# Unread products on TensorE over the drain, and the expert map turned one step later

### What is the reference?

```python
h = _layernorm(x) * (1 + ca) + sa
x = x + ga * attention(h)
h = _layernorm(x) * (1 + cb) + sb
logits = h @ router_w
e = argmax(logits); weight = softmax(logits)[e]
hid = gelu(h @ w1[e] + b1[e])          # exact gelu, F = 256
x = x + gb * weight * (hid @ w2[e] + b2[e])
```

### Which lines change?

`EARLY` goes from 12 to 14. In the last iteration and in the drain TensorE gets more products that nothing reads (`keep_busy`), and the last rank comes before its loads of expert numbers. VectorE counts the map at the end of the drain instead of after tile 2's output. TensorE turns the map at the end of tile step 9 instead of at its start, and VectorE takes it at step 10 instead of 9. ScalarE copies the w1 of tiles 2 to 5, which VectorE copied before.

```diff
@@ -51,12 +51,13 @@
 TURNS = NT // SLOTS
 
 
-EARLY = 12
+EARLY = 14
 EARLY_AT = 24
 EARLY_STEP = 2
 MAP_AT = EARLY_AT - 7
 PRIMED = 4
 FIRST = 2
+W1_BY_ACT = range(2, 6)
 LATE = 3
 
 AT_W1, AT_W2, AT_OUT = 2, 4, 5
@@ -443,6 +444,7 @@
         x_turned = sem("x_turned")
         x_t_ready = sem("x_t_ready")
         w1_ready = sem("w1_ready")
+        w1_copied = sem("w1_copied")
         hid_done = sem("hid_done")
         hid_ready = sem("hid_ready")
         y_done = sem("y_done")
@@ -809,6 +811,11 @@
                 need(act, hid_done, j - BUFS + 1)
                 act.copy(x_t[:, j % BUFS, :], turned[j % 2]).then_inc(x_t_ready, 1)
 
+            experts = []
+
+            def copy_w1(j):
+                act.copy(w1_e[:, j % BUFS, :], w1x_s[:, ds(experts[j], 1), :].rearrange("p o f -> p (o f)")).then_inc(w1_copied, 1)
+
             def gelu(n):
                 act.wait_ge(hid_done, n + 1)
 
@@ -825,12 +832,19 @@
                 copy_x(1)
                 take_att(last)
                 act.activation(table_first[:, 0:2], ident_s[:, 0:2], ACT.Gelu)
-                for n in range(FIRST):
-                    gelu(n)
+                gelu(0)
+                act.wait_ge(early_known, 32)
+                act.wait_ge(w_moe_loaded, 16 * LOADS_MOE)
+                experts.extend(load_many(act, expert_now, 0, W1_BY_ACT.stop, 0, E - 1))
+                copy_w1(2)
+                copy_w1(3)
+                gelu(1)
                 act.activation(table_first[:, 2:4], ident_s[:, 0:2], ACT.Exp)
                 router_exp(group_of(B - 2))
                 copy_x(2)
                 copy_x(3)
+                copy_w1(4)
+                copy_w1(5)
                 router_exp(group_of(B - 1))
                 act.activation(table_first[:, 4:6], ident_s[:, 0:2], ACT.Gelu)
 
@@ -944,12 +958,21 @@
                     last = pe.matmul(to, opt_t[:, t * P:t * P + P], w_gated[:, :], start=False, stop=True, skip_group_check=True)
                 last.then_inc(projected, 1)
 
-            def turn_h2(b):
-                pe.wait_ge(h2_ready, b.done())
-
+            def keep_busy(to, n):
+
+                heads = to.shape[1] // L
+                for _ in range(n):
+                    pe.matmul(to, before_s[:, :], k_stack[(B - 1) % 2][:, 0:heads, :], start=True, stop=True)
+
+            def h2_room(b):
                 pe.wait_ge(qk_ready, b.done(4))
                 if not b.ago(-4).there():
                     need(pe, counted, b.n - PAIRED)
+
+            def turn_h2(b):
+                pe.wait_ge(h2_ready, b.done())
+
+                h2_room(b)
                 for t in range(LT):
                     last = pe.transpose(h2_turn[:, t * P:t * P + P], rows[b.slot(RING_ROWS)][:, t, H2:H2 + D], ident_s[:, :])
                 last.then_inc(h2_turned, 1)
@@ -1014,7 +1037,12 @@
                 score(b, 5)
                 if b.ago(1).there():
                     turn_att(b.ago(1))
+                if b.n == B - 1:
+                    h2_room(b.ago(2))
+                    keep_busy(h2_turn, 3)
                 score(b, 6)
+                if b.n == B - 1:
+                    keep_busy(h2_turn, 3)
                 if b.ago(2).there():
                     turn_h2(b.ago(2))
                 score(b, 7)
@@ -1045,7 +1073,10 @@
 
             def expand(n):
                 pe.wait_ge(x_t_ready, n + 1)
-                pe.wait_ge(w1_ready, n + 1)
+                if n in W1_BY_ACT:
+                    pe.wait_ge(w1_copied, n + 1 - W1_BY_ACT.start)
+                else:
+                    pe.wait_ge(w1_ready, n + 1 - len(W1_BY_ACT) * (n >= W1_BY_ACT.stop))
 
                 need(pe, hid_ready, n - 1)
                 for f in range(FH):
@@ -1067,8 +1098,6 @@
                     if j == EARLY:
                         pe.wait_ge(map_ready, 1)
                     load_experts(j, min(SLOTS, NT - j))
-                if j == MAP_TURNED:
-                    turn_map()
                 if in_range(j):
                     turn_tile(j)
                 if PRIMED <= j - AT_W1 < NT:
@@ -1077,11 +1106,8 @@
                     contract(j - AT_W2 + 1)
                 elif j > 2 * PRIMED:
                     contract(j - AT_W2)
-
-            def keep_busy(c, n):
-
-                for _ in range(n):
-                    pe.matmul(scores[:, c, 0:2 * L], before_s[:, :], k_stack[(B - 1) % 2][:, 0:2, :], start=True, stop=True)
+                if j == MAP_TURNED:
+                    turn_map()
 
             def drain():
                 last = Batch(B - 1)
@@ -1091,18 +1117,18 @@
                 turn_tile(0)
                 turn_tile(1)
                 pe.wait_ge(exped, PAIRS * B - 1)
-                keep_busy(2, 1)
+                keep_busy(scores[:, 2, 0:2 * L], 3)
                 pe.wait_ge(early_known, 32)
                 pe.wait_ge(w_moe_loaded, 16 * LOADS_MOE)
                 expand(0)
                 pe.wait_ge(exped, PAIRS * B)
-                keep_busy(0, 1)
+                keep_busy(scores[:, 0, 0:2 * L], 3)
                 turn_att(last)
-                keep_busy(0, 2)
+                keep_busy(scores[:, 0, 0:2 * L], 2)
                 project_v(last)
-                keep_busy(0, 2)
+                keep_busy(scores[:, 0, 0:2 * L], 2)
                 turn_h2(last.ago(1))
-                keep_busy(0, 1)
+                keep_busy(scores[:, 0, 0:2 * L], 1)
                 project_out(last)
                 load_experts(0, PRIMED)
                 expand(1)
@@ -1110,17 +1136,20 @@
                 route(last.ago(1))
                 turn_tile(2)
                 contract(1)
+                keep_busy(scores[:, 2, 0:2 * L], 2)
                 rank(group_of(B - 2), B - 1)
                 turn_tile(3)
-                keep_busy(2, 2)
+                keep_busy(scores[:, 2, 0:2 * L], 2)
                 turn_h2(last)
                 expand(2)
+                keep_busy(scores[:, 2, 2 * L:4 * L], 2)
                 route(last)
                 expand(3)
+                pe.wait_ge(y_biased, 1)
+                keep_busy(scores[:, 0, 0:2 * L], 3)
+                rank(group_of(B - 1), B)
+                keep_busy(scores[:, 0, 0:2 * L], 4)
                 load_experts(PRIMED, EARLY - PRIMED)
-                pe.wait_ge(y_biased, 1)
-                keep_busy(0, 4)
-                rank(group_of(B - 1), B)
 
             over_batches(iteration, drain)
 
@@ -1696,16 +1725,14 @@
             def tile(j, s, turn):
                 if map_reload(j):
                     load_experts(j, min(SLOTS, NT - j))
-                if j == MAP_TURNED:
+                if j == MAP_TURNED + 1:
                     take_map()
                 n = j - AT_W2
                 if n < FIRST:
-                    fetch_w1(j)
+                    pass
                 elif n <= PRIMED:
                     whole_y(n)
                     fetch_w1(j)
-                    if n == FIRST:
-                        map_counts()
                 else:
                     if in_range(n):
                         bias_y(n)
@@ -1749,8 +1776,6 @@
                 weigh_values(last)
                 take_h2(norm)
                 weigh_rows(last.ago(2))
-                for j in range(FIRST, PRIMED):
-                    fetch_w1(j)
                 residual(last)
                 stats_x2(last)
                 means(False, True)
@@ -1781,6 +1806,7 @@
                 own_place(other)
                 note_place(other)
                 weigh_rows(last)
+                map_counts()
                 load_experts(PRIMED, EARLY - PRIMED)
 
             over_batches(iteration, drain)
```

### What does the profiler show before the change?

How to read it: one execution, slowest core, us unless ns; L and a number is a source line. 1 busy time by engine, 2 the same in 40 slices (tenths; PEclk the granted TensorE clock), 3 DMA queues, 4 the chain that set the end, 5 groups by cost and what they waited for, 6 DMA issues and landing times.

```text
span 626.6 us, 11856 instructions
## 1 busy us (share of the span) xinstructions
PE 478.7 (76%) x2529; PEld 267.4 (43%) x2531; DVE 557.6 (89%) x1430; ACT 543.4 (87%) x2310; POOL 497.4 (79%) x655
## 2 busy tenths in 40 slices
PE   5457877877787887787887877887876878988870
PEld 2123433433333443333433433333433568978760
DVE  5899999999999999999999999999999777877770
ACT  2599999999999999999999999999999646766650
POOL 4466777988889998989898989889977664777774
PEclk9555567566556556656556566556555568999995
DMA  6365554555554445544545556655553125677640
GB/s 192 103 184 148 135 136 127 154 146 151 147 159 150 148 148 149 142 144 140 144 136 143 151 156 172 182 169 157 148 160 106 50 90 176 203 190 202 187 126 1
DMA packets 75433, 91.66 MB, mean 146 GB/s; under 512 B 12926, under 2 KB 59044, under 8 KB 75360
## 3 DMA queue, kind: packets, MB, share of 16 engines
q1 hardware_dynamic: 66826, 72.93, 43.2%
q0 software_dynamic: 6560, 16.83, 7.2%
q10 hardware_dynamic: 1976, 1.15, 0.7%
HBM read 58.41 MB, written 33.29 MB: 146 GB/s over the span
## 4 chain that ended last, share of the span: by engine, by line
ACT 67%; DVE 11%; PE 8%; DMA 5%; issue 5%; POOL 2%; ACTq 1%; POOLq 0%; DVEq 0%; SPq 0%
ACT scores L785 66%; DVE neg_max L1218 3%; PE scores L1052 2%; DMA out_dram<-out_room,ids_s 2%; PE scores L1061 2%; DMA x_s<-table 2%; POOL out_dram L761 2%; DVE w_e L1670 1%; DVE y_biased_s L1675 1%; PE scores L1044 1%; DVE y_gated_s L1683 1%; DVE bn L1147 1%; PE scores L1084 1%; DVE out_room L1689 1%; ACTq L489 0%
## 5 line engine op out<-in xcount | busy, mean ns | idle before, releaser
L785 ACT ACTIVATE scores<-scores,neg_max 128x256 f32<-128x256 f32 x1024 | 468.6, 775 | 10.9 <-DVE neg_max L1218 10.8
L785 ACT ACTIVATION_READ_ACCUMULATOR scores<-scores,neg_max 128x1 f32 x1024 | 430.0, 536 | 0.0
L1218 DVE TENSOR_REDUCE neg_max<-scores 128x4 f32<-128x1024 f32 x256 | 308.8, 1210 | 5.7 <-PE scores L916 4.9
L916 PE MATMUL scores<-k_stack,q_stack 64*128 64x256 bf16 x1024 | 149.1, 390 | 76.0 <-ACT scores L785 63.9
L916 PEld LDWEIGHTS scores<-k_stack,q_stack 64*128 64x128 bf16 x1024 | 34.1, 106 | 160.9 <-ACT scores L785 119.9
L710 POOL DMA_INDIRECT table<-rows,place_i x64 | 66.1, 1033 | 20.0 <-issue 17.4
L761 POOL DMA_INDIRECT out_dram<-out_room,ids_s x65 | 65.9, 1014 | 19.8 <-issue 15.6
L817 ACT ACTIVATE hid<-scores,w_e 128x128 f32<-128x128 f32 x154 | 48.3, 365 | 20.0 <-PE scores L1052 18.7
L1052 PE MATMUL scores<-x_t,w_e 128*128 128x128 f32 x308 | 50.9, 290 | 1.6 <-ACT x_t L810 1.0
L1061 PE MATMUL scores<-w_s,hid 128*128 x308 | 49.4, 285 | 1.0 <-ACT hid L817 0.8
L944 PE MATMUL side_a<-w_gated,opt_t 128*128 128x128 f32 x128 | 49.7, 491 | 0.0
(11 more groups left out here) (178 smaller groups left out, 858.7 us busy)
## 6 DMA issues: line engine op xcount, KB each, us to landing
x_s<-table SPq DMA_DIRECT2D x77, 192.5 KB, 2.8
q_stack<-parts_dram SPq DMA_DIRECT2D x192, 64.0 KB, 2.8
parts_dram<-parts SPq DMA_DIRECT2D x31, 384.0 KB
k_stack<-parts_dram SPq DMA_DIRECT2D x186, 64.0 KB, 2.3
mod_b<-mod_rows SPq DMA_DIRECT2D x32, 256.0 KB, 4.5
x_s<-in_x_dram SPq DMA_DIRECT2D x13, 256.0 KB, 4.9
w1x_s<-in_w1x_dram SPq DMA_DIRECT2D x7, 258.0 KB, 4.3
w_s<-in_w_dram SPq DMA_DIRECT2D x7, 256.0 KB, 4.6
```

The costliest lines, as they stand in the source:

```text
L785: last = act.activation(buf[:, k * L:k * L + L], buf[:, k * L:k * L + L], ACT.Exp, bias=neg_max[:, p, n:n + 1], accum_out=exp_sum[:, p, n: ...
L916: last = pe.matmul(scores[:, c, at:at + L], q_stack[p][r, g + j, t * P:t * P + P], k_stack[p][r, g + j, :], start=True, stop=True)
L1218: dve.tensor_reduce(to, scores[:, (PAIRS * b.n + i) % RING, :].rearrange("p (e j m) -> p e j m", e=2, j=2), AX_X, ALU.max, negate=True).th ...
```

### How fast was the old version?

| | |
|---|---|
| time, median of 3 runs | 627.17 us (626.52 to 627.72) |
| the profiled execution | 628.4 us, span 626.6 us |
| PE / PEld busy | 478.7 us (76%) / 267.4 us (43%) |
| DVE busy | 557.6 us (89%) |
| ACT busy | 543.4 us (87%) |
| POOL busy | 497.4 us (79%) |
| chain that ended last | ACT 67%, DVE 11%, PE 8%, DMA 5%, issue 5%, POOL 2% |

### What happened to the run time?

The kernel needs nearly the same time, 0.45% more.

The change made the kernel slower. It takes 630.50 us (median of 23 runs, 627.17 to 632.32) against 627.17 us before (median of 23 runs, 625.83 to 629.54). The ratio is 1.0045, with a 95% interval of 1.0033 to 1.0058. The forecast was 621.4 us.

What follows compares the result with a forecast made beforehand. GpSimd's run of output stores was taken to bound the kernel's end. Terms 3.4 + 1 + 1.5 - 1 = 4.9, plus about 0.8, made 5.7 us less: 621.4 us, between 618.8 and 624.4.

Steps and rivals of the forecast that it cites:

- only ease loads that already come in time: Two more early tiles, from EARLY 14, were said to ease loads already in time; no cost was counted.
- the store cadence and the tail: GpSimd's 71 store steps at 1.32 us each and the 8.4 us after the last start were to stay.
- the new order: On TensorE, tile 5's contraction ahead of the map turn was to bring its product forward by about 3.4 us.
- the step by which unread products keep the clock high and shorten the last batch's chain: Filling TensorE's gaps with unread products was to shorten values, projection, logits and rank by 1 to 2 us.
- the last batch's chain: Values, projection, logits and rank of the last batch: 1 to 2 us shorter, entered in the sum as 1.5.
- the earlier start of the stores: GpSimd's run of stores was to begin near 518.7 instead of 524.4 us, 5.7 us less.
- the stretch behind it: Some 3 us on VectorE behind tile 5's contraction were to lose about 1 us if the clock stays high.
- taking the map first: VectorE takes the map before tile 5's output, which was to cost about 1 us.
- the weight copies that VectorE no longer makes: VectorE no longer copies four tiles' weights, ScalarE does so in idle time; about 0.8 us gained.
- The expansion at 515.63 us: Read as tile 7's expansion on TensorE, followed by a 2.10 us wait for the map.
- Unread products at the lower clock: Eleven additional products of 512 columns on the last batch's chain, about 0.43 us each, 4.7 us in all.
- The rival I named: Clock stays low, eleven additional unread products cost 4.7 us on the last batch's chain; about 628.5 us; slower had 0.05.

### Why was the prediction wrong?

**The main cause: register loads that begin off every fourth word.** The kernel got slower because `EARLY` went from 12 to 14, and with it the word at which SyncE, TensorE and VectorE begin to load the map's numbers into registers, 16 at a time. From word 12 such a load took 1.0 to 1.2 us; from word 14 it took 3.2 to 4.3 us, on all three engines and at all four reloads. (A reload takes the numbers of the next 16 tiles.) With the numbers kept two words further (word 16), and nothing else altered in the changed kernel, the time fell from 630.50 to 624.78 us, 2.6 us under the kernel before. With the same two words put into the kernel before, it rose from 627.35 to 632.49 us. Loads by themselves at the end of the program took 0.98 and 1.14 us from words 12 and 16 and 3.43 to 3.45 us from 13, 14 and 15. The Trainium skill, "Runtime: NRT & Kernel Launch", section "Instruction fetch mechanics", gives about 200 ns for each register "even for bulk", for loads that it calls uncached; the lists here lie in on-chip memory (SBUF), and it has no figure for those. Off the fourth word SyncE's loads come near it all the same (3.44 us for 16 is 0.21 us each); on it they don't: 0.98 to 1.14 us is 0.06 to 0.07 us each, and the measurement decides.

**The step that failed.** I held that two more early tiles "only ease loads that already come in time". I put their cost at nothing: I judged `EARLY` by the tiles that it preloads and did not look at what else it indexes. The load after the map lies in the open: SyncE's took 3.35 us, and the rows of tile 14 could move only from 521.71 us and were there at 524.05; TensorE's own took until 525.0, and it stood still for 3.56 us (0.38 us with the numbers at word 16). GpSimd's stores, which pace this stage, waited 3.81 us before tile 9's. By store 9, 3.3 of the 4.0 us by which store 5 had been ahead of the kernel before were gone.

**The step that failed with it.** I took the store cadence and the tail as fixed. Each later reload stopped TensorE again (3.57, 3.31 and 3.35 us). After the first of these stops its granted clock was 0.50 (1.2 GHz) for 5 us, and two stores waited 0.77 and 0.74 us for their tile. Of the 2.1 us that the profile shows lost between store 9 and the last (90.47 us after, 88.37 before), 1.3 went away when the loads began at word 16 (89.19 us). The other 0.8 need no cause in the change: a second profile of the kernel before has 89.23 us there.

**What held.** GpSimd's stores are the pace of the tile stage, and their start could be moved by contracting tile 5 ahead of the map's turn: at 514.95 instead of 519.65 us. From the turn of the map to store 5 it took 3.43 or 3.44 us in all four profiles with the new order, and 6.07, 5.87, 6.06 and 5.55 us in the four with the old one (the kernel before three times, and once with its map two words further).

**What the profiles don't show to be the change's.** The map was turned at 516.99 instead of 518.34 us, and the granted clock was 1.00 in both stretches of 10 us from 500 to 520 us instead of 0.77 and 0.67. But a second profile of the kernel before turned the map at 516.14 us, with clocks of 1.00 and 0.68, and started store 5 at 522.01 instead of 524.41 us. And with the added unread products taken away again, and the loads begun at word 16, the clocks were 0.83 and 1.00. So the step by which unread products keep the clock high and shorten the last batch's chain is neither shown nor refuted.

**What was off in size.** I had said 5.7 us for the earlier start of the stores, and the first pair of profiles has 4.0. The contraction itself came 4.7 us earlier, more than the 3.4 I had, but VectorE puts out tile 5 only behind tile 6's bias, and tile 6's contraction still stands behind the map turn. So the 4.0 us are made of the map's 1.35 us, which lie within the spread of the kernel before, and of 2.64 us less from the map turn to store 5 (6.07 us before, 3.43 after), which recurs in every profile (2.4 to 2.6 us against the three profiles of the kernel before). For the new order I had 3.4 us: 3.4 for the contraction and 1 for the stretch behind it, less 1 for taking the map first. My terms for the last batch's chain (1.5 us) and for the weight copies that VectorE no longer makes (0.8 us) show nowhere clear of that spread. With the loads mended the kernel gained 2.6 us in the timed runs, where I forecast 5.7; that is about what the new order alone brings between the map and store 5. Its run of stores was slightly slower (1.330 us a store against 1.321), but so was that of the second profile of the kernel before (1.333); between the stores the idle time was the same, 0.30 us, and the stores themselves took longer.

**Readings that were off.** The expansion at 515.63 us, ahead of the wait for the map, was tile 6's; tile 7's stood behind the map's turn, at 518.88, ahead of tile 5's contraction. Unread products at the lower clock were priced at 0.43 us each, while the row with three of them, 1.49 us, gives 0.50; and beside the eleven in the drain the change adds six of 256 columns in the last iteration, which had no price. 5.7 us less than 627.17 is 621.5, not 621.4. None of these decides the outcome.

**The rival I named.** Unread products at a low clock eating the gain was the way to slower that I gave 0.05. It was not that: the clock was high in the profile, and with all of those products in place and the loads begun at word 16 or 12 the kernel took 624.78 and 625.54 us. How much the products themselves bring is open: without the added ones the ratio to the kernel before was 0.9976 (0.9961 to 0.9991), with them, the loads begun at word 16 in both, 0.9956 (0.9940 to 0.9972).

### What carries over to other kernels?

When a constant changes, follow it to every address that is built from it, and compare the short queue instructions (register loads, moves) of the two programs as well as the busy work; here they are not counted as busy and moved the time by 5.7 us. Begin a register load of several numbers at a multiple of four 4-byte words from the start of the list, by leaving words unused: two unused words were the whole difference here. Sixteen numbers loaded faster than fifteen, so padding the count to a multiple of four may pay too; no run here tried it in a kernel. Profile an unchanged kernel twice before putting a shift of 1 or 2 us within the profile down to a change: here its stores started 2.4 us apart. A load of runtime numbers that stands between a decision and the work that it steers can lie on the path on each engine that needs it: here SyncE's 3.35 us lay on it whole, and TensorE's own load ended last of all.

### What was not expected of the hardware?

- A register load of 16 numbers costs 0.98 to 1.14 us from word 12 or 16 of a list and 3.43 to 3.45 us from 13, 14 or 15. Eight cost 0.69 against 1.84 us, four 0.46 against 1.03. One number costs 0.44 us from word 14 and 0.28 to 0.36 us from word 76, two from word 14 cost 0.63. All but those from word 76 are single loads on SyncE, after the tiles.
- The penalty is there on all three engines that reload the map: from 1.0 to 1.1 us up to 3.2 to 3.5 on SyncE, from 1.1 to 1.2 up to 3.9 to 4.3 on TensorE, and from 1.1 to 1.2 up to 3.6 to 4.1 on VectorE. Traffic has little to do with it: SyncE took 3.35 us at the map with the kernel's traffic around it, and 3.44 us from the same word when all outputs were stored.
- Fifteen numbers from word 12 took 1.55 us, longer than sixteen (0.98). Two loads ahead of the map also got counts that are no multiple of four with the change: TensorE's ten numbers from word 4 took 1.35 us where eight took 0.61, and SyncE's fourteen from word 0 took 1.65 us where twelve took 1.21.
- The same program reached a granted clock of 0.77 in one execution and 1.00 in another between 500 and 510 us, and its stores started 2.4 us apart.
